# Two 3x3 convolution layers on one core: one pool of row slots on a timetable, and layer 1 from the last row to the first

## The diff under test

Cache and ring become one pool of 25 slots. A plan made ahead of the run gives each load a place in a timetable and the slot that is free first. The spilled rows are the first 9 of an image (15 before), and layer 1 goes from the last row to the first, so the rows left in SBUF are used first. 16 rows of the next image are loaded ahead (18 before), and 17 are only counted (14 before). The output of step k is put in the slot of row k + 1. The step of the edge strip is 8 matmuls that contract 128 partitions (48 before, of 32), with another layout of its data and weights, and it runs behind row 0 of layer 0; the eviction of the last row of layer 0 is cut in 4, each part counted as it comes. The first weights need 19 small VectorE steps in place of 28.

```diff
-CACHED = [m for m in range(1, 24) if m % 4]
-STREAM_X = [m for m in range(XROWS) if m not in CACHED]
-STREAM_Y = [m for m in range(YROWS) if m not in CACHED]
-STREAM_S = [m for m in range(1, ROWS + 1) if m not in CACHED]
-NC, NS = len(CACHED), len(STREAM_S)
-RING = 7
-W0, W1 = 448, 256
-STEPS = 1 + YROWS + ROWS
+SLOTS = 25
+KEPT = 16
+SPILL = 9
+W0, W1 = 320, 256
+STEPS = YROWS + 1 + ROWS
 EARLY = 26
 
 
+def step_0(b, l):
+    return b * STEPS + l + (l > 0)
+
+
 def step_strip(b):
-    return b * STEPS
-
-
-def step_0(b, l):
-    return b * STEPS + 1 + l
+    return b * STEPS + 1
 
 
 def step_1(b, k):
-    return b * STEPS + 1 + YROWS + k
+    return b * STEPS + YROWS + 1 + (ROWS - 1 - k)
+
+
+def kept(b):
+    return KEPT if b else SLOTS
+
+
+def visited(b):
+    return range(kept(b), ROWS + 1)
+
+
+def visit_row(m):
+    return 1 + (m - KEPT) * 25 // (ROWS + 1 - KEPT)
...
+def clock(t):
+    return t + 2 * ((t + STEPS - YROWS - 1) // STEPS)
+
+
+def wanted_loads():
+    loads = []
     for b in range(B):
-        for m in STREAM_X:
-            visits.append((step_0(b, m - 2), "x", b, m))
-        if b + 1 < B:
-            for n, m in enumerate(STREAM_S):
-                visits.append((step_0(b, 1 + n * 25 / len(STREAM_S)), "s", b + 1, m))
-        for m in STREAM_Y:
-            visits.append((step_1(b, m - 2), "y", b, m))
-    visits.sort()
-    return visits
+        for m in visited(b):
+            loads.append((clock(step_0(b - 1, visit_row(m))) - 4 if b else m - 400, "visit", b, m))
+        for m in range(XROWS):
+            if m >= kept(b):
+                at = clock(step_0(b, m - 1)) - 5
+            elif b:
+                at = clock(step_1(b - 1, ROWS - 1)) + 3 + 22 * m / KEPT
+            else:
+                at = m - 300
+            loads.append((at, "x", b, m))
+        for m in range(SPILL):
+            loads.append((clock(step_1(b, m)) - 5, "y", b, m))
+    return sorted(loads)
+
+
+def plan_stays():
+    free = [(n - 500, n) for n in range(SLOTS)]
+    last, n_loads, n_stores = [None] * SLOTS, [0] * SLOTS, [0] * SLOTS
+    stays = {}
+    for at, kind, b, m in wanted_loads():
+        free.sort()
+        since, slot = free.pop(0)
+        n_loads[slot] += 1
+        if kind == "visit":
+            until = max(at, since) + 4.5
+        elif kind == "x" and m < SPILL:
+            until = clock(step_0(b, m)) + 4
+            n_stores[slot] += 1
+        elif kind == "x" and m > ROWS:
+            until = clock(step_0(b, ROWS)) + 1
+        elif m:
+            until = clock(step_1(b, m - 1)) + 4
+            n_stores[slot] += 1
+        else:
+            until = clock(step_1(b, 0)) + 1
+        free.append((until, slot))
+        stays[kind, b, m] = last[slot] = Stay(kind, b, m, slot, last[slot], n_loads[slot], n_stores[slot])
+    return stays, n_stores
...
+            def wait_free(stay):
+                if stay.kind == "visit":
+                    sp.wait_ge(x_counted, stat_number[stay.b, stay.m])
+                elif stay.kind == "x" and stay.m > ROWS:
+                    sp.wait_ge(conv_done, step_0(stay.b, ROWS) + 1)
+                elif stay.kind == "y" and stay.m == 0:
+                    sp.wait_ge(conv_done, step_1(stay.b, 0) + 1)
                 else:
-                    sp.dma_start(x_view(slot), x[b, m]).then_inc(ring_landed[v % RING], 16)
-
-            def load_cached(b, m):
-                n = CACHED.index(m)
-                if b:
-                    sp.wait_ge(cache_stored[n], 16 * b)
-                sp.dma_start(x_view(cache[:, n]), x[b, m]).then_inc(cache_landed[n], 16)
+                    sp.wait_ge(*stored(stay))
+                    if stay.kind == "x" and stay.m < SPILL:
+                        sp.wait_ge(y_counted, row_count(stay.b, stay.m))
+
+            def load(stay):
+                if stay.after:
+                    wait_free(stay.after)
+                slot, done = slots[:, stay.slot], slot_landed[stay.slot]
+                if stay.kind == "y":
+                    sp.wait_ge(*stored(stays["x", stay.b, stay.m]))
+                    sp.dma_start(slot, mid[stay.b, stay.m]).then_inc(done, 16)
+                else:
+                    sp.dma_start(x_view(slot), x[stay.b, stay.m]).then_inc(done, 16)
...
+            def evict_y(b, l):
+                t = step_0(b, l)
+                act.wait_ge(conv_done, t + 1)
+                to = y_view(place("x", b, l))[:, :, :, 0:DUOS]
+                source = acc[t % 2][:, :, :].rearrange("p a (f i) -> p a f i", f=PAIR)
+                if l == ROWS:
+                    for a in range(UNITS):
+                        evict(to[:, a], source[:, a], 0).then_inc(evicted, 1)
+                else:
+                    evict(to.rearrange("p a f i -> p (a f) i"), source.rearrange("p a f i -> p (a f) i"),
+                          0).then_inc(evicted, 1)
...
             def convolve_strip(t):
...
+                to = acc[t % 2][:, 0, 0:UNITS * PAIR * YROWS].rearrange("p (a n) -> p a n", a=UNITS)
+                moving = x_strip[:, :, :, :, :, :].rearrange("p k h a f l -> p k h a (f l)")
+                for kind in range(2):
+                    for half in range(HALVES):
+                        for side in range(2):
+                            units = slice((side + kind) % 2, UNITS, 2)
+                            last = nc.tensor.matmul(to[quadrant(half, side), units, :],
+                                                    w_conv[:, 256 + 32 * kind:288 + 32 * kind],
+                                                    moving[:, kind, half, units, :], start=True, stop=True,
+                                                    skip_group_check=True)
                 last.then_inc(conv_done, 1)
...
             for b in range(B):
-                t = step_strip(b)
-                free(t)
-                bias_x(b)
-                pe.wait_ge(weights_ready, 2 * b + 1)
-                pe.wait_ge(bias_ready, 2 * b + 1)
-                pe.wait_ge(x_padded, 3 * b + 1)
-                convolve_strip(t)
                 for l in range(YROWS):
                     t = step_0(b, l)
                     free(t)
                     if l == 0:
-                        pe.wait_ge(x_padded, 3 * b + 2)
+                        pe.wait_ge(weights_ready, 2 * b + 1)
+                        pe.wait_ge(x_padded, 3 * b + 1)
+                    if l == 2:
+                        pe.wait_ge(bias_ready, 2 * b + 1)
                     if l == ROWS:
                         pe.wait_ge(x_padded, 3 * b + 3)
-                    if l + 1 not in CACHED:
-                        pe.wait_ge(*landed("x", b, l + 1))
...
+                    if l == 0:
+                        t = step_strip(b)
+                        free(t)
+                        bias_x(b)
+                        pe.wait_ge(x_padded, 3 * b + 2)
+                        convolve_strip(t)
...
-                for k in range(ROWS):
+                pe.wait_ge(y_bottom_padded, b + 1)
+                for k in reversed(range(ROWS)):
```

More of the change, by code:

```diff
@@ L1 @@
+from collections import namedtuple
 from contextlib import ExitStack
@@ L59, in layout_x @@
                     rows[:, :, h, side, :, fp, f] = band[:, :, :, odd::2]
[L60 to L63, removed]
+                half, a = fp // 2, fp % 2 + 2 * h
+                for kind, columns in enumerate(((0, W // 2 - 1), (0, 1))):
+                    for dt in range(2):
+                        for n, column in enumerate(columns):
+                            part = band[:, dt:dt + YROWS, :, column]
+                            strips[:, dt, n, :, kind, half, a, f] = part.transpose(0, 2, 1)
+    return rows.reshape(B, XROWS, P, ROW), strips.reshape(B, P, 2 * HALVES * UNITS * PAIR * YROWS)
 def layout_out(o):
@@ L104, in layout_weights @@
     if layer == 0:
-        parts += [in_order(0, layout_blocks(w, dt, 1, 1), layout_blocks(w, dt, 0)) for dt in range(2)]
-        parts += [layout_blocks(w, dt, 0, 0) for dt in range(2)]
+        first, second = np.arange(P)[:, None] < 64, np.arange(P)[:, None] // 32 % 2 == 0
+        for one, other in (((1, 1), (0, 0)), ((0, None), (1, None))):
+            by_row = [np.where(second, layout_blocks(w, dt, *one), layout_blocks(w, dt, *other)) for dt in range(2)]
+            parts.append(np.where(first, by_row[0], by_row[1]))
     return np.concatenate(parts, 1)
@@ L132, in layout_constants @@
     return np.concatenate(parts, 1).astype(np.float32)
[L135 to L138, removed]
-    for b in range(B):
-        for m in STREAM_X:
-            visits.append((step_0(b, m - 2), "x", b, m))
-        if b + 1 < B:
-            for n, m in enumerate(STREAM_S):
-                visits.append((step_0(b, 1 + n * 25 / len(STREAM_S)), "s", b + 1, m))
-        for m in STREAM_Y:
-            visits.append((step_1(b, m - 2), "y", b, m))
-    visits.sort()
-    return visits
+Stay = namedtuple("Stay", "kind b m slot after loads stores")
+def clock(t):
```

(228 more changed lines are left out.)

93 lines of the change are left out of this document (38 added, 55 removed).

## The computation

```python
# x: (8, 8, 1024, 1024) f32; both convolutions 3x3, stride 1, pad 1, 8 -> 8 channels, plus bias
def _gn(v, G=4, eps=1e-5):
    B_, C_, H_, W_ = v.shape
    g = v.reshape(B_, G, C_ // G, H_, W_)
    m = jnp.mean(g, axis=(2, 3, 4), keepdims=True)
    s = jnp.var(g, axis=(2, 3, 4), keepdims=True)
    return ((g - m) / jnp.sqrt(s + eps)).reshape(v.shape)

x = x + _L0_conv_ref(_gn(x), L0_conv_weight, L0_conv_bias)
x = x + _L1_conv_ref(_gn(x), L1_conv_weight, L1_conv_bias)
```

## Baseline

| | before |
|---|---|
| median of 3 runs | 2763.25 us (2760.35 to 2763.83) |
| profiled execution: its own time, its span | 2771.43 us, 2769.6 us |
| mean granted TensorE clock | 0.941 |
| busy: PE, VectorE, ScalarE | 2335.7 us (84%), 1393.2 us (50%), 1041.9 us (38%) |
| DMA | 933.67 MB, mean 337 GB/s |
| chain that ended last | PE 64%, DMA 27%, VectorE 5% |

### Profiler output for the unedited kernel

How to read it: one execution, slowest core, us unless ns; L and a number is a source line. 1 busy time by engine, 2 the same in 40 slices (tenths; PEclk the granted TensorE clock), 3 DMA queues, 4 the chain that set the end, 5 groups by cost and what they waited for, 6 DMA issues and landing times.

```text
span 2769.6 us, 107164 instructions
## 1 busy us (share of the span) xinstructions
PE 2335.7 (84%) x50816; PEld 956.2 (35%) x50816; DVE 1393.2 (50%) x2508; ACT 1041.9 (38%) x569; POOL 64.3 (2%) x310
## 2 busy tenths in 40 slices
PE   0498978989799896998969989699886998879898
PEld 0243423433234342333323333243332433324343
DVE  7886225943269332683327833287333873236500
ACT  0143433434234342443424434244342443334444
POOL 0000000000000000000000000000000000000000
PEclk9999999999899898999989999899998999989999
DMA  9667998689977899778997789967899778993787
GB/s 399 267 267 310 395 424 337 276 315 416 424 277 293 325 413 420 272 291 319 423 397 286 299 325 422 389 252 297 337 422 387 282 303 335 423 381 148 295 334 304
DMA packets 129030, 933.67 MB, mean 337 GB/s; under 512 B 14544, under 2 KB 14800, under 8 KB 15952
## 3 DMA queue, kind: packets, MB, share of 16 engines
q1 hardware_dynamic: 73728, 531.23, 48.3%
q10 hardware_dynamic: 54864, 395.58, 35.0%
HBM read 532.00 MB, written 394.76 MB: 335 GB/s over the span
## 4 chain that ended last, share of the span: by engine, by line
PE 64%; DMA 27%; DVE 5%; issue 2%; ACT 1%; POOL 0%; SPq 0%; ACTq 0%; POOLq 0%
PE acc L790 34%; PE acc L765 29%; DMA ring<-layer_out 12%; DMA out<-cache 5%; DMA ring<-x 3%; DMA out<-ring 3%; DMA layer_out<-ring 2%; DMA cache<-x 2%; DVE y_stats L534 2%; DVE s_stats L534 1%; ACT ring L448 1%; DVE y_stats L552 1%; DMA bias_in<-b 1%; PE acc L741 0%; PE acc L721 0%
## 5 line engine op out<-in xcount | busy, mean ns | idle before, releaser
L448 ACT ACTIVATE cache<-acc,out_bias 128x2048 f32<-128x2048 f32 x288 | 566.8, 1968 | 702.5 <-PE acc L765 391.9
L534 DVE BATCH_NORM_STATS2 y_stats<-cache 128x6 f32<-128x512 f32 x576 | 354.8, 681 | 846.4 <-DMA cache<-x 846.4
L790 PE MATMUL acc<-cache,w_conv 32*32 32x512 f32 (+1 forms) x18432 | 741.9, 601 | 30.7 <-issue 16.2
L448 ACT ACTIVATE ring<-acc,out_bias 128x2048 f32<-128x2048 f32 x232 | 456.5, 1968 | 801.9 <-PE acc L765 496.3
L790 PE MATMUL acc<-ring,w_conv 32*32 32x512 f32 (+1 forms) x14848 | 652.0, 662 | 125.4 <-POOL ring L409 72.9
L765 PE MATMUL acc<-cache,w_conv 32*64 32x512 f32 x9216 | 598.0, 606 | 15.4 <-issue 15.1
L765 PE MATMUL acc<-ring,w_conv 32*64 32x512 f32 x7424 | 509.2, 630 | 64.4 <-POOL ring L409 49.6
L790 PEld LDWEIGHTS acc<-cache,w_conv 32*32 32x32 f32 x18432 | 324.6, 103 | 387.5 <-issue 294.3
L790 PEld LDWEIGHTS acc<-ring,w_conv 32*32 32x32 f32 x14848 | 245.5, 108 | 443.2 <-issue 391.6
L552 DVE BATCH_NORM_STATS2 y_stats<-ring 128x6 f32<-128x510 f32 x480 | 294.9, 677 | 200.7 <-ACT ring L448 200.7
L552 DVE BATCH_NORM_STATS2 y_stats<-cache 128x6 f32<-128x510 f32 x576 | 353.9, 677 | 80.4 <-ACT cache L448 80.2
(11 more groups left out here) (68 smaller groups left out, 240.8 us busy)
## 6 DMA issues: line engine op xcount, KB each, us to landing
ring<-x SPq DMA_DIRECT2D x240, 1024.0 KB, 8.4
cache<-x SPq DMA_DIRECT2D x144, 1024.0 KB, 11.3
out<-cache ACTq DMA_DIRECT2D x144, 1024.0 KB, 11.1
layer_out<-ring ACTq DMA_DIRECT2D x120, 1028.0 KB, 7.4
ring<-layer_out SPq DMA_DIRECT2D x120, 1028.0 KB, 16.4
out<-ring ACTq DMA_DIRECT2D x112, 1024.0 KB, 9.9
x_strip<-strips SPq DMA_DIRECT2D x8, 272.0 KB, 5.1
const_t<-consts ACTq DMA_DIRECT2D x1, 429.5 KB, 3.4
```

Source lines behind the costliest of these rows:

```text
L448: return nc.scalar.activation(to, source, ACT.Identity, bias=out_bias[:, bias:bias + 1], scale=1.0)
L534: last = nc.vector.bn_stats(stats[:, at:at + 6], slot[:, j * BANK:(j + 1) * BANK])
L790: last = nc.tensor.matmul(to, w_conv[q, z:z + 32], moving, start=start and dt == 0, stop=not start and dt == 1, skip_group_check=True)
```

## Timing with the edit

New time over old: 0.946, so faster.

The changed kernel takes 2615.12 us (2613.28 to 2616.41), the kernel before 2763.54 us in the same comparison: a ratio of 0.946 (95% interval 0.9442 to 0.9477), 148 us less, where 343 us less was forecast. The first fence has lines of the page.

What follows compares the result with a forecast made beforehand. TensorE was taken to bound layer 0, the DMA rings layer 1. Saving 44 us on each of seven batches of about 335 us and 35 us on the last takes 343 from 2763: 2420 us, range 2340 to 2515 us.

Steps and rivals of the forecast that it cites:

- the gain of layer 1: Layer 1: 57 row transfers in place of 65 at 2.47 us, 142 us for about 167, 25 us less a batch.
- The step that failed: layer 0: Layer 0: 44 rows or 109 us of transfers stay under 132 us of TensorE, so TensorE sets the pace.
- the wait for late rows of layer 0: Late in layer 0: a wait for a row load goes, about 6 us less a batch.
- the turns: Two turns between layers, estimated 20 us: split last eviction, 8 strip matmuls and row 0 first save about 8 us.
- a separate term for the clock: Whole batch: a lower clock after fewer pauses gives back a further 5 us.
- The last image: Last batch of the run: it has no prefetch and saves perhaps 35 us.
- The strongest case for slower: Layer 1, steps 18 to 26: bunched transfers, urgent rows blocked in one ordered load queue; 2800 us, slower given 0.03.

## Looking back

### Why the direction was right and the size was wrong

**The main cause of the gain.** TensorE no longer waits in layer 1 for spilled rows to come back: the steps over 6.3 us there cost 23.7 us an image before and cost 1.7 now, while the whole image gained 23.2 us (338.4 to 315.2). The prediction put the gain of layer 1 down to the volume, 8 rows fewer for the rings. The runs show otherwise. The new kernel with 15 rows still spilled moved more bytes than the kernel before (951 against 934 MB), and yet it ran in 2662 us, 102 us less, with 2.7 us an image left in such steps. So the waits went with the new pool, load order and direction of layer 1. Going from 15 to 9 spilled rows gave the other 47 us, 5.6 of its 6.3 us an image in steps of layer 0 in full rings (DMA share 0.95 and over). In the old ring and order, 88 MB less of spill traffic gave 105 us and left about half of those waits (12.7 of 23.7 us). The two parts overlap: 102 and 105 us alone, 148 us together. Whether the reversed order or the pool with its deeper list of loads does more was not tried apart.

**The step that failed: layer 0.** The prediction held its 44 rows, or 109 us of transfer, to be hidden under 132 us of TensorE at 4.0 us a row, and put the cost of full rings to TensorE at nothing. The rows were not spread over the layer. The timetable gives an order and a slot to each load but no time: SyncE issues a load as soon as its slot is free, so the rings are full up to about row 19, at 0.5 to 0.8 in most of the rows up to 26, and near zero in the last six. And TensorE is slower beside full rings even when no row is awaited: 17.5 steps an image carry 11.1 us, 0.63 us each. That gave back 8.4 us an image, more than the wait for late rows of layer 0 that went (7.3 us, forecast as 6). So from row 2 on layer 0 lost about 1 us where 6 were forecast.

That full rings are the cause was shown both ways. DRAM-to-DRAM copies that nothing waits for, put into the idle end of layer 0, cost 83 us; three quarters of the counted rows' traffic taken away, spread over the partitions, gave 38 us.

What TensorE lacks there is, by the traces, its own instructions. They come in 16 KB packets on the same rings (394 of them; 50176 matmuls and as many weight loads are 392 times 256). The packets come every 6.2 us (median) while the rings are full and every 5.5 us otherwise, but that alone proves nothing, since a slower TensorE would ask for them less often. The places of the lost time do. Against the pace of undisturbed steps, TensorE falls 77 us behind in rows 2 to 32 of layer 0 of images 2 to 7, and 67 of these lie within 24 neighbouring matmuls out of every 128, at one place an image; 128 matmuls with their weight loads are the 256 instructions of a packet. Wherever it lost more than 0.7 us between two matmuls, the loss ended 1.2 to 1.6 us behind the end of such a packet. From the chain of waits of one layer 0, 1074 to 1140 us:

```profile
1079.51 0.85 issue
...
1098.70 0.85 issue
...
1116.79 0.85 issue
...
1135.44 0.98 issue
```

These four lie 382 to 384 matmuls apart, three times 128, and end 1.4 to 1.5 us behind packets that ended at 1079.0, 1098.0, 1116.2 and 1135.0 us. The boundaries between them show little or no "issue": the loss there is a few tenths of a us, in matmuls that are shown as busy. The Trainium skill, "Runtime: NRT & Kernel Launch", section "Instruction fetch mechanics", says that a sequencer fetches 16 KiB blocks of 256 instructions over its own DMA queue, and that the cost is mostly hidden; the trace agrees on the block, and on the hiding only while the rings have room (4.0 us a step at a share of 0.02, 4.6 us in full rings), and the measurement decides. Why the packets come late in full rings is open: halving the data packets to 4 KB gained nothing (2626 us).

**Where the missing 195 us are.** The forecast was 44 us an image, and images 2 to 7 gained 23.2. Of the 21 us between, layer 0 has about 7, layer 1 between 5 and 6, the turns about 3 and a separate term for the clock 5; over the first seven images that is 148 us. The last image missed its term by 41 us, and the two profiled spans differ by some 6 us more than the medians do.

**Layer 1.** Forecast 25 us less, by 8 rows fewer at 2.47 us; measured 20 us, with the turn in it (186.0 to 166.0). The size is near, the account was not: 57 rows at the rings' rate do not set its end now, since TensorE waits for almost none. Its 27 steps in full rings cost 17.6 us over 4.0 us a step, where 21 such steps cost 15.9 before.

**The turns.** Forecast 8 us less, measured about 5: 4.6 us from row 0 ahead of a strip of 8 matmuls, 1.0 us in the last step, none in the turn from layer 0 to layer 1 (15.4 to 15.6). There VectorE counts the last but one row (2.48 us) and works on the statistics so far (2.1 us) before it comes to the last row, so that it was not ready for that row's first quarter. The forecast had 5 us more for a higher clock after fewer pauses. The mean granted clock did rise, from 0.941 to 0.971, but the step times add up to the image without a term of its own: what it gave is inside them and was not measured apart.

**The first and the last image.** The last was to save 35 us, and lost 6: 289.7 us became 295.6. Taking 100 us and seven periods of 335 us from 2763 leaves 318 us for it before; its steps in the trace give 289.7, and outside the turns between layers none is over 6.3 us, so it had no long waits to lose. Its steps in full rings now cost 12.8 us over 4.0 us each, before about 5. Six images at 23.2 us, 20.6 us in the first and this loss make 154 us; the two spans differ by 155.

The strongest case for slower, an ordered load queue that blocks urgent rows, did not come: SyncE does wait for stores (896 us at one line), but TensorE waited 0.3 us for a late row's edge copy.

### What to carry to other kernels

A transfer that nothing waits for isn't free once the rings are full: look for steps of one engine that lengthen with the DMA share while no data wait is named, see whether the lost time comes back every 256 instructions, and price the engine's step at that share, not at its best. An order of loads is no timetable; loads that are issued when a slot comes free bunch, and a mean of 325 GB/s can hide a stretch at 425 and one at zero. When two parts of a change relieve the same wait, test each alone, for their gains do not add.

### What the runs showed of the hardware that was not expected

- TensorE's row step of 192 instructions took 4.0 us beside rings at 0.02 (1173 to 1189 us) and 4.6 us on average beside full ones in layer 0, at the same granted clock of 1.00 (1102 to 1121 us); the profile still shows TensorE as busy for 17.25 of 18.10 us. Most of the lost time lies at one place in every 256 instructions, behind a late instruction packet.
- With the counted rows loaded in 32 neighbouring partitions, the median 8 KB packet took 551 ns in a slow stretch (780 to 790 us) and the upper quartile in layer 0 was 371 ns. With 32 partitions taken every fourth, median and upper quartile in layer 0 were 309 ns. The Trainium skill, "SBUF — State Buffer", section "SBUF: two separate sides", names the ports of the DMA side as one place where transfers meet, which would fit; no run here shows the ports themselves.
- In the run with copies the windows with pauses of 2.2 and 2.4 us had a granted clock of 0.88 and 0.86, a mix of 2.4 and 1.2 GHz, where the stretch ahead had 1.00. A late instruction packet can thus come with a lower clock; what that cost was not measured apart.
